# First attention of a two-layer MoE kernel: the products of the similarities with gamma on VectorE's queue instead of GpSimd's

### Which function is being tuned?

```python
kv  = k_v @ W_k.T + b_k
out = einsum('bij,bjd->bid', layernorm(x), kv)
sim = einsum('bid,bjd->bij', out, kv) * 512 ** -0.5
sim = (sim - mean(sim)) * rsqrt(var(sim) + 1e-6) * ln_gamma + ln_beta   # gamma, beta: one value per column
x   = x + tanh(g_xattn[0]) * softmax(sim)
# then: layernorm(x) @ gate_kernel -> softmax -> top 8 of 32 experts for each of the 2048 rows
```

### What was edited?

The four products of a sequence leave POOL's queue, where they stood after the first 24 scatters of the sequence before, and stand at the head of DVE's step, before `keys` and the maxima. Operands, shapes and semaphores (`sn_r` before, `sg_r` after) stay the same.

```diff
@@ GpSimd
-                def gammas(b):
-                    for j in range(SJ):
-                        until(pool, sn_r, SJ * b + j + 1)
-                        pool.tensor_tensor(sim[:, j, :], sim[:, j, :], gamma[:], ALU.mult).then_inc(sg_r, 1)
-
                 power_s(0)
-                gammas(0)
                 power2(0)
                 power_s(1)
-                gammas(1)
                 pool.wait_ge(tab_init, 32)
                 with pool.Fori(1, B - 1) as b:
                     scatter(b - 1, range(0, 13))
@@
                     power_s(b + 1)
                     scatter(b - 1, range(15, 24))
-                    gammas(b + 1)
                     scatter(b - 1, range(24, M))
@@ VectorE
                 def step(b, more):
                     step = Steps(dve, dve_s, b * DVE_A)
+                    for j in range(SJ):
+                        until(dve, sn_r, SJ * b + j + 1)
+                        dve.tensor_tensor(sim[:, j, :], sim[:, j, :], gamma[:], ALU.mult).then_inc(sg_r, 1)
                     if more:
                         keys(b + 1)
                     for j in range(SJ):
```

### What does the profiler show before the change?

How to read it: one execution, slowest core, us unless ns; L and a number is a source line. 1 busy time by engine, 2 the same in 40 slices (tenths; PEclk the granted TensorE clock), 3 DMA queues, 4 the chain that set the end, 5 groups by cost and what they waited for, 6 DMA issues and landing times. The chain is left out here.

```text
span 3001.9 us, 48082 instructions
## 1 busy us (share of the span) xinstructions
PE 2497.6 (83%) x12326; PEld 1850.6 (62%) x12327; DVE 1586.8 (53%) x2987; ACT 1149.3 (38%) x1931; POOL 1492.2 (50%) x1542
## 2 busy tenths in 40 slices
PE   5421688988888894599999999999999997589995
PEld 3310577777777773365666656665656664588995
DVE  5541344444434443566665666566666665344673
ACT  3320334444334442344444444444444443233552
POOL 2576466666655664144444444444444444065553
PEclk8655799999988996799999999999999999599997
DMA  3111467776766766200000000000000001336885
GB/s 143 46 60 58 125 154 156 160 158 141 165 135 150 157 123 152 77 14 14 13 9 5 13 13 13 14 13 13 13 13 13 13 1 40 148 65 157 236 250 145
DMA packets 97345, 254.19 MB, mean 85 GB/s; under 512 B 16401, under 2 KB 20882, under 8 KB 94994
## 3 DMA queue, kind: packets, MB, share of 16 engines
q0 software_dynamic: 52800, 112.40, 19.7%
q1 hardware_dynamic: 44434, 140.70, 13.4%
HBM read 174.47 MB, written 82.77 MB: 86 GB/s over the span
## 5 line engine op out<-in xcount | busy, mean ns | idle before, releaser
L1230 POOL TENSOR_TENSOR X<-X,s_pT 128x512 f32<-128x512 f32 x256 | 336.0, 1344 | 487.2 <-ACT s_pT L1272 487.2
L827 POOL DMA_INDIRECT sum_a<-e_y,e_sidx x162 | 260.8, 1610 | 110.3 <-issue 62.5
L961 PE MATMUL e_gu<-e_x_hi,e_gu_hi 128*128 128x256 f32 x972 | 282.4, 291 | 16.3 <-issue 14.2
L962 PE MATMUL e_gu<-e_x_lo,e_gu_hi 128*128 128x256 f32 x972 | 280.7, 289 | 0.0
L963 PE MATMUL e_gu<-e_x_hi,e_gu_lo 128*128 128x256 f32 x972 | 279.7, 288 | 0.0
L918 DVE TENSOR_TENSOR e_h<-e_gu,e_sg 64x256 f32<-64x256 f32 (+1 forms) x162 | 68.9, 425 | 331.3 <-ACT e_sg L872 272.0
L800 POOL DMA_INDIRECT e_x<-rows_a,e_gidx x166 | 193.4, 1165 | 97.7 <-POOL e_gidx L797 70.0
L1430 PE MATMUL s_b<-s_pT,kv 128*128 128x512 f32 x512 | 230.0, 592 | 0.0
L961 PEld LDWEIGHTS e_gu<-e_x_hi,e_gu_hi 128*128 128x128 f32 x972 | 194.5, 200 | 25.4 <-issue 21.1
L1335 DVE TENSOR_REDUCE s_top<-s_a 128x1 f32<-128x512 f32 x256 | 158.7, 681 | 81.8 <-PE s_a L1406 81.8
L1222 POOL TENSOR_TENSOR s_s<-s_pT 128x512 f32<-128x512 f32 x64 | 83.0, 1297 | 231.8 <-ACT s_pT L1262 231.8
(11 more groups left out here) (338 smaller groups left out, 6464.9 us busy)
## 6 DMA issues: line engine op xcount, KB each, us to landing
e_raw_gu<-in_gu_a SPq DMA_DIRECT2D x32, 768.0 KB, 4.4
f_raw_gu<-in_gu_b SPq DMA_DIRECT2D x17, 1408.0 KB, 6.6
e_raw_dn<-in_dn_a SPq DMA_DIRECT2D x32, 512.0 KB, 6.4
f_raw_dn<-in_dn_b SPq DMA_DIRECT2D x17, 768.0 KB, 9.4
t_acc<-sum_a SPq DMA_DIRECT2D x8, 1024.0 KB, 6.7
s_raw<-in_heads SPq DMA_DIRECT2D x16, 512.0 KB, 3.3
s_rawv<-in_heads_v SPq DMA_DIRECT2D x16, 320.0 KB, 3.7
sum_a<-a_zeros SPq DMA_DIRECT2D x18, 256.0 KB
```

Of the source, the lines that this page charges most:

```text
L827: pool.indirect_dma_start(out=accs[s], out_offset=bass.IndirectOffsetOnAxis(ap=sidx[:, s:s + 1], axis=0), in_=y[:, s, :], in_offset=None, ...
L961: pe.matmul(out, w_hi, x_hi[:, c, :], start=(c == 0), stop=False)
L962: pe.matmul(out, w_hi, x_lo[:, c, :], start=False, stop=False)
L1230: pool.tensor_tensor(rows, rows, y[:, j, :], ALU.add).then_inc(x_r, 1)
```

### How fast was the old version?

| what | value |
|---|---|
| time, median of 3 runs | 3007.83 us (2994.57 to 3023.7) |
| the profiled execution | 3003.57 us, span 3001.9 us |
| PE busy over the span | 2497.6 us (83%) |
| DVE busy | 1586.8 us (53%) |
| POOL busy | 1492.2 us (50%) |
| ACT busy | 1149.3 us (38%) |
| L350, the products with gamma | 16 instructions on POOL, median 1266 ns |
| L343, the table scatters | 128 on POOL, 127.9 us busy, mean 999 ns |
| L516, beta and the maximum | 16 on DVE, median 691 ns, longest 1571 ns |

### What was predicted before the run?

The prediction took POOL's queue to bound steps 1 and 2 of the first attention; -5.1 + 0.8 - 5.1 + 2.6 = -6.8 us, with nothing elsewhere, gave 3001 us, range 2986 to 3015.

### Faster or slower?

| | before | after |
|---|---|---|
| time, median | 3004.3 us (4 runs, 2994.57 to 3023.7) | 3053.69 us (4 runs, 3044.89 to 3057.66) |
| profiled execution | span 3001.9 us | 3057.66 us, span 3056.0 us |
| first expert stage, first to last transposes of rows | 320.0 to 1145.3 us: 825.3 us | 311.3 to 1201.0 us: 889.7 us |

What follows compares the result with a forecast made beforehand.

Steps and rivals of the forecast that it cites:

- What bounds the attention: First attention, steps 1 and 2: POOL's queue bounds the step; DVE waits 5.12 and 8.75 us for the last scatter.
- The sum for the attention, -6.8 us: First attention: -5.1 + 0.8 in step 1, -5.1 + 2.6 in step 2, nil elsewhere; 0.2% of the program.
- DVE's four products: Head of each attention step on DVE: four added products of about 0.65 us each, 2.6 us together.
- The delay of POOL's second power in step 2: First attention, step 2: moments already wait for TensorE's similarities, so POOL's second power comes the full 2.6 us later.
- DVE's relief while POOL multiplies: First attention: DVE's 32-column operation takes 4.42 us meanwhile; DVE gets some 4.3 us back, only slack before a wait.
- The rest of it does not see the change: Everything in the program outside the edited first attention: claimed unaffected by the change.
- the chance of 0.03 for slower by over 1%: Whole kernel: chance 0.03 of slower by over 1%, against 0.94 within 1% and 0.03 faster by over 1%.
- The way to the slower side: First attention: DVE's added 2.6 us shows in all four steps, POOL's freed time becomes waits; +10 us, 3018 us.

### Why was the prediction wrong?

The main cause of the measured outcome: the edit took 20 instructions out of POOL's queue, ahead of the first expert stage, and so moved POOL's loop of that stage to a place where each tile takes 0.1 us longer between two small copies. That is enough for POOL's gathers of rows to reach the DMA queues behind the load of an expert's weights instead of ahead of it. The stage went from 825.3 to 889.7 us, and the kernel from 3004.3 to 3053.69 (ratio 1.0152).

Point by point (a step of the attention's loop finishes one of the four sequences, 0 to 3, and prepares the next):

- What bounds the attention, POOL's queue of scatters with the products in it: right. Where the products left it, the table entries of the two middle sequences were written 4.4 and 7.5 us earlier.
- The sum for the attention, -6.8 us: right in kind and near in size, and that in part by luck. From a step's first scatter to the writing of the next entries, step 1 took 3.9 us less (forecast 4.3) and step 2 3.1 less (forecast 2.5), together 7.0; the next stage began 8.7 us earlier, so 1.7 lie outside these two steps, where the forecast had nothing. DVE's four products took 2.50 to 2.55 us (estimated 2.6). The delay of POOL's second power in step 2, put at the full 2.6 us, was the mis-sized term: counted from the step's first scatter the power came 1.7 us later, and POOL's wait there grew from 2.08 to 2.89 us.
- DVE's relief while POOL multiplies, called slack: right; the 4.42 us of a small operation became 0.17, and the wait behind it grew from 5.12 to 8.81 us.
- "The rest of it does not see the change", which put everything behind the edited stage at nothing without a reason: this step failed. The first expert stage took 64.4 us more. With the change and 20 no-ops on POOL, which put its later code back to where it stood, the kernel took 2998.57 us (0.9965 of before, 0.9930 to 1.0001), and the loss was gone. Without the change, but with 236 no-ops, the loss came in full: 3063.14 us (1.0186). So neither the earlier start of the stage nor DVE's longer program made it.
- The range, 2986 to 3015 us, and the chance of 0.03 for slower by over 1%: both rested on that step. The way to the slower side that I named, DVE's work showing in all four steps for +10 us, did not happen.

How 0.1 us becomes 64. In an expert's first tile DVE splits the next expert's weights by a subtraction in two instructions, one right behind the other. A gather that starts within 0.1 us ahead of the first of them, or up to 0.02 us behind its start, takes 0.97 to 1.04 us; one that starts 0.05 to 0.8 us behind it ends within 0.05 us of the end of the second, in the traces of before, of after and of the kernels with no-ops (0.10 us late: 1.77 us; 0.35: 1.51; 0.59: 1.27). Then the second gather ends behind the issue of 1.28 MB of weights instead of ahead of it, its rows land 4.5 us after that end in the median instead of 2.4, PE idles 3.1 to 4.3 us, and its products take 0.62 us instead of 0.38 for a while, in the tile looked at closely at a granted clock of 0.50 (1.2 GHz) where it was 1.00 (2.4 GHz) up to the wait; the mean granted clock of the stage fell from 0.91 to 0.85. Tile and next tile together take 23.4 instead of 18.8 us. Before, 15 of 29 such tiles had the gather ahead of the weights; after, none.

The links that runs isolate: the lateness (five no-ops in POOL's loop of the kernel before, which made the gather 0.13 us later: 3061.88 us, 1.0191, none of 29 ahead; two no-ops, 0.05 us later: 3026.45 us, 1.0034, 6 of 29 ahead), and the order of rows and weights (with the weights told to wait for the rows, in the kernel after with its late POOL: 2993.53 us, 0.9945). What holds the gather, DVE's subtraction, is read from the traces and not isolated: with a memset ahead of the subtraction, gathers that started 0.16 us ahead of the subtraction were held all the same, at 3060.13 us. The Trainium skill, page "SBUF — State Buffer", section "Who interferes with whom", says that a DVE instruction with two SBUF inputs and a GpSimd instruction that reads SBUF contend for ports that only one of them can have; by that rule a gather that comes behind the subtraction waits for its end, and the traces without the memset agree (within 0.05 us of it). The trace of before shows the other direction too: DVE's small subtraction of 4.42 us ended at 127.15 us, 0.05 us behind the end of POOL's four products. The same section of the Trainium skill says that such a DVE instruction was not seen to stall a DMA of GpSimd's; here gathers behind one took 1.77 us instead of 1.03, and what was measured decides. The gathers held in the kernel with the memset do not follow from that rule alone.

That the place of code costs time is shown by the two kernels padded with no-ops; why this place does is not. That 236 places forward act like 20 back fits a period of 256 instructions, or of a divisor of 256; no other place was tried. The Trainium skill, page "Runtime: NRT & Kernel Launch", section "Instruction fetch mechanics", says that an engine's instructions are fetched in blocks of 256 and that passing from one to the next is mostly hidden; the period fits, and the 0.1 us a tile was not hidden here. That a border of blocks lies between those two copies is inferred.

### What carries over to other kernels?

Adding or taking instructions on an engine moves all of its later code, and can change the pace of loops that the edit does not touch; so compare the time of every stage, and before blaming an edit, pad the engine with no-ops to the old length as a control (here 3053.69 us became 2998.57). Where 0.1 us decides over 64, as here, look for two transfers or two engines whose order flips from tile to tile and that nobody ordered, and order them. One wait, the weights behind the rows, took the loss away with POOL as late as after the change (2993.53 us, 0.9945 of before).

### What did the runs show of the hardware that was not expected?

- The same three copies of a POOL loop, with the same data, took 0.10 us a tile more 20 places earlier in POOL's program (from the first copy to the second 0.13 and 0.23 us), and 0.08 us more 236 places later (0.21). The loop's branch slowed with them: from its end to the next instruction of POOL it was 0.11 us before, 0.22 in after and 0.20 with 236 no-ops; with the 20 no-ops it was 0.11 again.
- The switch from a gather of 1.03 us to one held to the end of DVE's subtraction is sharp: without a memset ahead of it, starts up to 0.02 us behind the subtraction's pass, starts from 0.05 us on are held, and between them both occur.
- The rows of an indirect gather of two times 128 rows landed 2.3 to 2.5 us after the end of its second half where that end came some 0.5 to 1.4 us ahead of the issue of 1.28 MB of weights (15 tiles of before); where it came 0.6 to 0.7 us behind the issue, they landed after 4.2 to 5.4 us (43 tiles of before and after).
